# More bf16 filler matmuls before the first t product, both Wq-Wk folds in a row, and a new order of VectorE, ScalarE and GpSimd around group 1

## What was changed

TensorE runs 22 instead of 10 bf16 matmuls on ones at the start, five more after the two halves of the Wq-Wk fold, and five after the transposes of group 0, which now come behind both halves. The transposes of group 1 move behind both of the first Wv-Wo folds. ScalarE and VectorE take their work of these stages in another order: mask and maximum of sequence 0 come before standardising group 1. GpSimd waits until group 1 is standardised before it scales the rows of group 0.

```diff
--- before.py
+++ after.py
@@ -28,7 +28,8 @@
 P = 128
 EPS = 1e-5
 MASKED = 3.0e38
-WARMING = 10
+WARMING = 22
+KEPT_WARM = 5
 
 THIRDS = 3
 
@@ -528,9 +529,12 @@
 
 
 
+            def keep_warm(n):
+                for _ in range(n):
+                    pe.matmul(y_bank[:, :], ones[:, 0:P], ones[:, :], start=True, stop=True)
+
             pe.wait_ge(ones_done, 1)
-            for _ in range(WARMING):
-                pe.matmul(y_bank[:, :], ones[:, 0:P], ones[:, :], start=True, stop=True)
+            keep_warm(WARMING)
 
 
             for m in range(2):
@@ -541,9 +545,10 @@
                         mm = fold(FOLD_A[n], n, j, w_qk[:, 0, :, :], w_qk[:, 1, :, :])
                         if j == 3:
                             mm.then_inc(fold_a, 1)
-                if m == 0:
-                    pe.wait_ge(ident_done, 1)
-                    kv_transposes(0)
+            keep_warm(KEPT_WARM)
+            pe.wait_ge(ident_done, 1)
+            kv_transposes(0)
+            keep_warm(KEPT_WARM)
             t_first(0)
             t_first(1)
             t_first(2)
@@ -553,11 +558,11 @@
             scores(0, 0)
             t_first(6)
             t_first(7)
-            kv_transposes(1)
             b_fold(0)
             scores(0, 1)
+            b_fold(1)
+            kv_transposes(1)
             t_beside(1, 0)
-            b_fold(1)
             t_beside(1, 1)
             for s in range(1, GB + 2):
                 g, k = s // GB, s % GB
@@ -741,19 +746,19 @@
             a_hi_part(1)
             act.wait_ge(cols_in, 16)
             act.activation(tanh_g[:, :], col[:, G_XATTN:G_FFN + 1], ACT.Tanh).then_inc(gates_done, 1)
-            kv_transposed(0)
             a_hi_part(2)
             a_hi_part(3)
+            kv_transposed(0)
             t_first(0)
             t_first(2)
             t_first(4)
             t_first(6)
+            exp_half(0, 0)
+            b_hi_part(0)
             kv_transposed(1)
-            exp_half(0, 0)
             t_beside(1, 0)
             exp_half(0, 1)
             t_beside(1, 1)
-            b_hi_part(0)
             b_hi_part(1)
             for s in range(1, GB + 2):
                 g, k = s // GB, s % GB
@@ -1010,14 +1015,14 @@
             mean_var(1)
             variance(1)
             t_first(3)
-            standardise(1)
+            t_first(5)
             mask_half(0, 0)
-            t_first(5)
             max_half(0, 0)
             t_first(7)
-            lat_lo(1)
+            standardise(1)
             mask_half(0, 1)
             max_half(0, 1)
+            lat_lo(1)
             statistics(2)
             mean_var(2)
             rsum_half(0, 0)
@@ -1226,6 +1231,7 @@
                                mask_u8[:, :, :].rearrange("p b f -> p (b f)"), -1.0, MASKED, ALU.add,
                                ALU.mult).then_inc(mask_done, 1)
             rstd(1)
+            pool.wait_ge(z_done, 2)
             scale_rows(0)
             pool.wait_ge(gates_done, 1)
             pool.tensor_scalar(b2_gated[:, :], row[:, B2, :], tanh_g[:, 1:2], None, ALU.mult).then_inc(b2_done, 1)
```

## What the kernel has to compute

```python
def layernorm(x):                            # eps 1e-5
    return (x - mean(x)) / sqrt(var(x) + eps)
# per sequence: 64 context rows (features), 64 latent rows, D = 128, 16 heads of 64
lat0 = layernorm(x)
kv   = concat([layernorm(ctx) * gm + bm, layernorm(lat0) * gl + bl])     # 128 x 128
q    = (layernorm(lat0) * gl + bl) @ Wq * 64 ** -0.5
k, v = kv @ Wk, kv @ Wv
sim  = q @ k.T + mask                                                    # per head
o    = concat_heads(softmax(sim) @ v) @ Wo
x1   = x + tanh(g_xattn) * o
out  = x1 + tanh(g_ffn) * (gelu(layernorm(x1) @ U1 @ V1 + b1) @ U2 @ V2 + b2)
```

## Where the time went without the edit

| what | value |
|---|---|
| median time | 158.2 us |
| profiled execution | 159.1 us |
| its span, slowest core (core 2) | 157.2 us |
| spans of the 8 cores | 152.3 to 157.2 us |
| mean granted clock, core 2 / core 7 | 0.966 / 0.989 |
| TensorE matmul busy | 143.0 us (91%) |
| ScalarE busy | 116.0 us (74%) |
| VectorE busy | 111.9 us (71%) |
| GpSimd busy | 68.6 us (44%) |

### One profiled run, no edit

How to read it: one execution, slowest core, us unless ns; L and a number is a source line. 1 busy time by engine, 2 the same in 40 slices (tenths; PEclk the granted TensorE clock), 3 DMA queues, 4 the chain that set the end, 5 groups by cost and what they waited for, 6 DMA issues and landing times.

```text
span 157.2 us, 3051 instructions; the slowest of 8 cores (152.3 to 157.2 us)
## 1 busy us (share of the span) xinstructions
PE 143.0 (91%) x1060; PEld 127.6 (81%) x1060; DVE 111.9 (71%) x280; ACT 116.0 (74%) x401; POOL 68.6 (44%) x76
## 2 busy tenths in 40 slices
PE   6448987999999799999999999999999999999882
PEld 2137976999998699999999999999998988899441
DVE  1055887568898799989486766898789867445842
ACT  3015536589999999998899989787798996664650
POOL 1021196257461719644253735449753856012400
PEclk9975899699999999999999999999999999999999
DMA  3939980000000000000000000000000000000012
GB/s 46 155 137 180 281 306 14 2 2 4 0 0 0 0 4 0 0 2 0 4 0 0 4 0 2 2 6 0 0 0 0 4 0 0 0 4 0 4 63 67
DMA packets 3150, 5.09 MB, mean 32 GB/s; under 512 B 608, under 2 KB 1760, under 8 KB 3136
## 3 DMA queue, kind: packets, MB, share of 16 engines
q1 hardware_dynamic: 2704, 4.38, 10.4%
q10 hardware_dynamic: 432, 0.53, 1.7%
HBM read 4.38 MB, written 0.52 MB: 31 GB/s over the span
## 4 chain that ended last, share of the span: by engine, by line
PE 69%; DMA 9%; DVE 7%; ACT 6%; issue 5%; POOL 1%; SPq 1%; DVEq 0%; ACTq 0%; POOLq 0%
PE bank L368 16%; PE bank L311 12%; PE bank L312 11%; PE bank L313 11%; PE bank L405 7%; DMA w_qk<-wkT 5%; PE bank L443 5%; ACT probs L684 4%; DMA mask_u<-mask 3%; PE bank L318 2%; DVE kv L859 2%; PE bank L486 1%; PE bank L513 1%; PE bank L499 1%; DVE pt_lo L907 1%
## 5 line engine op out<-in xcount | busy, mean ns | idle before, releaser
L1155 POOL TENSOR_TENSOR probs<-probs,rsum 128x512 f32<-128x512 f32 x32 | 33.2, 1042 | 49.4 <-DVE rsum L902 49.2
L684 ACT ACTIVATE probs<-bank,neg_max 128x128 f32<-128x128 f32 x128 | 45.9, 393 | 3.3 <-DVE neg_max L895 3.3
L368 PE MATMUL bank<-kvT,tT 128*128 128x128 f32 x256 | 33.9, 278 | 0.6 <-DVE tT L881 0.5
L368 PEld LDWEIGHTS bank<-kvT,tT 128*128 128x128 f32 x256 | 31.9, 193 | 2.0 <-issue 0.6
L684 ACT ACTIVATION_READ_ACCUMULATOR probs<-bank,neg_max 128x1 f32 x128 | 29.8, 233 | 0.0
L667 ACT ACTIVATE tT<-bank 128x512 f32<-128x512 f32 x28 | 17.3, 619 | 9.7 <-PE bank L313 9.5
L907 DVE TENSOR_TENSOR pt_lo<-bank,pt_hi 128x512 fp32r<-128x512 f32 x32 | 21.5, 678 | 1.7 <-ACT pt_hi L690 1.6
L895 DVE TENSOR_REDUCE neg_max<-bank 128x4 f32<-128x512 f32 x32 | 22.1, 690 | 0.8
L311 PE MATMUL bank<-latT_hi,a_hi 128*128 128x256 f32 x64 | 20.9, 327 | 0.9 <-DVE latT_lo L865 0.9
L890 DVE TENSOR_TENSOR bank<-bank,mask_add 128x256 f32<-128x256 f32 x32 | 13.6, 425 | 10.4 <-PE bank L368 10.3
L690 ACT ACTIVATE pt_hi<-bank 128x512 fp32r<-128x512 f32 x32 | 20.0, 641 | 0.2 <-PE bank L405 0.2
(11 more groups left out here) (101 smaller groups left out, 280.0 us busy)
## 6 DMA issues: line engine op xcount, KB each, us to landing
w_qk<-wqT ACTq DMA_DIRECT2D x2, 256.0 KB, 7.8
raw<-kv_in SPq DMA_DIRECT2D x2, 256.0 KB, 7.1
w_qk<-wkT SPq DMA_DIRECT2D x2, 256.0 KB, 8.4
w_vo<-wvT SPq DMA_DIRECT2D x1, 512.0 KB, 6.7
w_vo<-wo SPq DMA_DIRECT2D x1, 512.0 KB, 8.6
raw<-kv_in SPq DMA_DIRECT2D x1, 512.0 KB, 9.5
x<-x_in SPq DMA_DIRECT2D x1, 512.0 KB, 9.6
out<-raw SPq DMA_DIRECT2D x3, 128.0 KB, 1.9
```

Of the source, the lines that this page charges most:

```text
L368: mm = pe.matmul(sc_bank[h][:, n * P:(n + 1) * P], tT[:, g % 2, k, 2 * c:2 * c + 2, :].rearrange("p h q -> p (h q)"), kvT[:, g % 2, k, :], ...
L684: mm = act.activation(probs[:, e, c, :], sc_bank[h][:, n * P:(n + 1) * P], ACT.Exp, bias=neg_max[:, e, c:c + 1], accum_out=sums[:, e, c:c ...
L1155: pool.tensor_tensor(v, v, rsum[:, s % 2, HB * h:HB * (h + 1)].unsqueeze(2).to_broadcast([P, HB, KV]), ALU.mult).then_inc(probs_done, 1)
```

## Forecast, written ahead of the run

The prediction took TensorE (91% of the span busy) to bound the pipeline after the first 31 us. Its terms, 0.6 + 2.5 - 1.6 = 1.5 us gained, gave 156.7 us, range 155.4 to 158.1 us.

## Measured

The edit cost 1.4% of the run time.

The changed kernel took a median of 160.52 us against 158.16 us; the ratio is 1.0143 (95% interval 1.0115 to 1.0171). Single executions of several kernels ran much longer with one die at a clock of 0.79 to 0.90 (here one of four, at 179.04 us); the medians in this document are over all executions, the ratios leave these out. The profiled execution took 160.66 us, its slowest core (core 5) spans 158.7 us, the eight cores 153.8 to 158.7 us.

The account below looks back on a forecast made before the run.

Parts of the forecast that it names:

- Head: Start to first scores: more warming matmuls hold the clock, first t about 0.5 us earlier; 0.6 us gained.
- Middle: Around group 1's standardising: copies, mask and maximum first, GpSimd waits; 2.5 us gained from waits and clock together.
- Given back: Before group 1's first t: TensorE idles about 1.5 us, clock may fall later, costing about 1; 1.6 us lost.
- The way to the other side: Before group 1's first t: idle over 1.5 us, clock halved 3 us, first normalisation held; 159.0 us; slower 0.09.

Follow-up runs that it names:

- the head alone: Kernel before plus 22 warming matmuls, both Wq-Wk fold halves in a row, five fillers on either side of group 0's transposes; 156.09 us, ratio 0.9879.
- the run that held GpSimd's rows back even longer: Changed kernel, group 1's transposes ahead of the second Wv-Wo fold part, GpSimd's scaling held until group 1's low latents are written; 158.31 us, ratio 1.0050.

## Looking back

### Why the prediction was wrong

I forecast a gain of 1.5 us, 156.7 us, and the kernel became slower, 160.52 against 158.16 us (ratio 1.0143, which is 2.3 us). **The main cause is the new order of the middle stage, which sends group 1 through its transposes too late and leaves TensorE without work behind them.** With the old head and only this order changed, the kernel took 160.88 us where the kernel before took 157.67 (ratio 1.0169). It costs in two ways. At full clock it costs 2.6 us: that is the difference between the changed kernel with its two gaps filled with bf16 matmuls (158.40 us, ratio 1.0041) and the kernel with the head of the change alone (156.09 us, ratio 0.9879). And the gaps of 1.57 and 0.69 us around group 1's first t came with a fall of TensorE's clock to half, 1.2 GHz, on six of eight cores (on four of them ahead of the second gap), which costs 1.6 us more: the changed kernel's ratio 1.0143 against 1.0041 with the gaps filled. The head alone gives 1.9 us (1 - 0.9879), and 2.6 + 1.6 - 1.9 = 2.3 us. That sum proves nothing, as its terms are differences of the same ratios; the first is uncertain by about 0.8%, the second by about 0.4%. The start of the last scores, counted from each core's first fold matmul, is a second reading (median of eight cores): 110.5 us before, 108.8 with the head alone, 111.4 with the gaps filled, 113.5 with the change, so 1.7 won, 2.6 lost at full clock and 2.1 lost by the fall.

Step by step:

- *Head, a gain of 0.6 us.* Right in mechanism and too small. More warming matmuls kept the clock at 1.00 where the profile before had 0.66 and 0.50; both halves of the fold took 2.08 us together, while before the second alone took 2.08 us. With the head alone the kernel gained 1.9 us. I had charged it with VectorE's statistics of group 1, which did hold the first scores on two cores (1.03 and 1.47 us of TensorE's idle before them), but as a median those came 1.3 us sooner all the same (9.96 against 11.24 us after the first fold). On top of the new middle order, though, the head won next to nothing: 160.88 us without it (ratio 1.0169), 160.52 us with it (1.0143). It brought group 1's first t 1.5 us sooner, but the clock then stayed down longer (mean from 24 to 40 us 0.79 on four cores and 0.89 on two, against 0.89 on all eight without it), and 1.0 us of the 1.5 was lost again. Why it stays down longer behind the faster head, no run here shows.
- *Middle, a gain of 2.5 us for waits and clock.* This step failed most. It was read from one core. In the profile before, core 2 had a clock of 0.60 from 28 to 31 us, and the other seven had 1.00 there, so 1.2 us of it existed on one core only. It was not nothing, since the time is the slowest core's: core 2 spanned 157.2 us and the next core 155.0. In 13 further executions of the kernel before, the slowest core had a mean clock as low as core 2's (0.962 to 0.966) in eight; an estimate from their spans is that without such cores the median of the slowest would be 155.3 instead of 155.7 us, so the term was worth about 0.4 us. The 3.12 us that standardising took beside GpSimd did fall to 1.11. But most of the cores did not need that: with the head alone and VectorE's order untouched, standardising took 1.12 us on five cores of eight, because it then came before the vectors that GpSimd waits for had landed.
- *Given back, 1.6 us.* The idle was forecast at 1.5 us and measured at 1.57. A second one of 0.69 us, before the second t, was not in the forecast: the second fold part used to stand there. What failed is that I counted the idle and not the delay. TensorE's later chain hangs on when group 1's first t starts. That was 15.5 us after the first fold with the head alone and 17.9 us with the change, 2.4 us later, because group 1 is standardised 2.5 us later and its transposes wait for a fold part besides. And the fall of the clock, priced at about 1 us with a "may", came on six cores and cost 1.6 us. In place of 2.5 won and 1.6 lost, 0.9 us gained in all, stands a loss of 2.6 + 1.6 us.
- *The way to the other side, 159.0 us.* It named a longer idle, a halved clock on work that used to be fast, and a held normalisation. The halved clock is what happened, and the price was too low; the idle was no longer than I had thought. In the changed kernel TensorE showed no wait for the normalisation; in the run that held GpSimd's rows back even longer it did, 0.81 us.

The later order is held up at three places, and freeing one did not help. With VectorE standardising group 1 at its old place, but TensorE's order as changed, the kernel took 161.23 us: group 1 was ready and lay for more than four microseconds. With the transposes put ahead of the second fold part, it took 160.70 us: GpSimd's addition, which the change had moved to this very spot, stretched VectorE's subtraction of the latents from 0.42 to 1.50 us. With that collision taken away as well, it took 158.31 us, the first t came 17.2 us after the first fold, and one core lost its clock instead of six. That is still 2.6 us behind the kernel with the head alone at the last scores: 1.7 us because the first t is later (17.2 against 15.5), with VectorE still standardising late, and 1.0 us because the normalisation is held. No run moves VectorE's standardising back together with the other two repairs, so what its place costs is not shown.

That stretch bears on a page: the Trainium skill, "SBUF — State Buffer", section "Who interferes with whom", says that VectorE and GpSimd share one pair of ports as "an exclusive lock", where the later one waits for the whole instruction. The trace agrees: the subtraction started 0.04 us behind an addition of 1.26 us and ended 1.08 us late.

On the clock, the Trainium skill, "TensorE: Matmul & The Clock Gate", section "What's actually happening", says that "the default state is throttled, and activity releases the throttle". The runs agree on that: with the same two gaps filled, the clock stayed at 1.00 on all eight cores. Why two of the eight cores kept 1.00 over the unfilled gaps, at the same 1.57 and 0.69 us, no run here shows.

### What to carry to other kernels

Price a reordering by when the first product of the next stage starts, not by the idle it leaves in one engine, and put the step that starts a long chain over other engines ahead of work that depends on nothing; here two fold parts and a set of scores ahead of group 1's transposes kept the whole loss (161.23 us) even with group 1 ready in time. Read a clock figure on all cores before it enters a sum: one core's stretch of 0.60 was worth 1.2 us on paper, nothing on the seven others, and in the time of the slowest core only what separates it from the next. Gains measured one at a time need not add up: the head won 1.2% alone and about 0.3% on top of the new middle order. Where a wait can't be removed, a few matmuls on constants in it are cheap: eight of them, on ones, won back 1.6 of the 2.3 us lost.

### What the runs showed of the hardware that was not expected

A gap of 1.57 us in TensorE and one of 0.69 us, with 1.0 to 1.7 us of work between them, came with a fall from full clock to 1.2 GHz on six of eight cores in the changed kernel, on all eight with the old head and on seven with VectorE's old order; with gaps of 0.49 and 0.69 us it was one core. On four of the six cores of the changed kernel the fall came ahead of the second gap: the matmuls before it already took 0.41 instead of 0.28 us. A VectorE subtraction of two SBUF operands, 0.42 us alone, took 1.50 us behind a GpSimd addition that had started 0.04 us earlier, and four VectorE operations that standardise a group took 1.11 us alone and 3.12 beside GpSimd.
